# Attention over 1,601 keys on one core: key rows seven apart, paired key reads, one piece of maxima rows, new slots, V evacuated by ACT

### Which function is being tuned?

```python
x = x + xattn(layernorm(x), ctx, ctx, mask, ...)     # x: 32 x 64 x 128, ctx: 32 x 1601 x 128, 16 heads of 8
x = x + linear_attn(layernorm(x), ...)
x = x + moe_ffn(layernorm(x), ...)                   # 8 experts, the best 2 weighted

def xattn(query, key, value, mask, Wq, bq, Wk, bk, Wv, bv, Wo, bo):
    q, k, v = heads(query @ Wq.T + bq), heads(key @ Wk.T + bk), heads(value @ Wv.T + bv)
    scores = einsum('bhqd,bhkd->bhqk', q, k) / sqrt(8)
    scores = where(mask, scores, 1e-9)               # the mask is all true here
    attn = softmax(scores)
    return einsum('bhqk,bhkd->bhqd', attn, v) merged @ Wo.T + bo
```

### What does the change do?

Rows of a slot lie 7 partitions apart from partition 8 on, where they lay 8 apart from partition 2 on. The six reads of a batch's keys go through two semaphores, and a read is issued once the one two before it has landed. The six rows of maxima (three bf16 parts for two heads) come out of one matmul group as partitions 0 to 5, are evacuated by one ScalarE instruction in place of four, and are put into six query rows seven apart by a new transfer (`move_m`). V is evacuated by ScalarE, where VectorE did it. Positions of the pieces in the tables are new, and in a position where VectorE has both, reduction steps come before `norm_o`.

```diff
-MROW0 = 2
-M_ROWS = ((0, 2), (32, 33), (64, 66), (96, 97))
+ROW0, ROW_STEP = 8, 7
+M_PARTS = 3
+M_SLICE = slice(49, 85, 7)
...
-MISC = {-39: ("k", 0), -35: ("k", 1), -34: ("k", 2), -31: ("k", 3), -20: ("v", 0), -14: ("v", 1), -12: ("v", 2),
-        -11: ("v", 3), -4: ("m", 0), 16: ("o", 0)}
-MAX_AT = {-18: (0, 1), -16: (2, 3), -15: (4, 5), -13: (6, 7), -11: (8, 9), -10: (10, 11), -8: (12, 13), -6: (14, 15)}
-EVAC_M = {-4: (0, 1), -3: (2, 3)}
+MISC = {-39: ("k", 0), -35: ("k", 1), -33: ("k", 2), -31: ("k", 3), -21: ("v", 0), -16: ("v", 1), -11: ("v", 2),
+        -10: ("v", 3), -4: ("m", 0), 24: ("o", 0)}
+MAX_AT = {-17: (0, 1), -15: (2, 3), -14: (4,), -13: (5,), -12: (6, 7), -10: (8, 9), -9: (10,), -8: (11, 12),
+          -7: (13, 14), -6: (15,)}
-LOADS = {-46: "ctx", -28: "k_write", -26: "k_read"}
+LOADS = {-48: "ctx", -28: "k_write", -26: "k_read", -4: "m_rows"}
...
-            return slice(MROW0 + j, P, 8)
+            return slice(ROW0 + j, ROW0 + j + 15 * ROW_STEP + 1, ROW_STEP)
...
                 for j, part in enumerate(K_OF_SLOT):
+                    if j >= 2:
+                        sp.wait_ge(kst_in[j % 2], b * 48 + 16 * (j // 2))
                     src = k_scr[part, :, :, :, 0:SK].rearrange("a r p n -> (a r) p n")
-                    sp.dma_start(kst[buf][rows_of(j), :, 0:SK], src).then_inc(kst_in, 16)
+                    sp.dma_start(kst[buf][rows_of(j), :, 0:SK], src).then_inc(kst_in[j % 2], 16)
+
+            def move_m(b, queries):
+
+                sp.wait_ge(mrow_evac, b + 1)
+                sp.dma_start(queries[M_SLICE, :, :], mrows[:, :, :]).then_inc(m_in, 16)
...
-                for n in parts:
-                    lo, hi = M_ROWS[n]
-                    last = nc.scalar.activation(queries[lo:hi, :, :],
-                                                misc[lo:hi, :].rearrange("m (p q) -> m p q", q=SQ), ACT.Copy)
+                if not first:
+                    act.wait_ge(m_in, b * 16)
+                nc.scalar.activation(mrows[:, :, :], misc[0:2 * M_PARTS, :].rearrange("m (p q) -> m p q", q=SQ),
+                                     ACT.Copy).then_inc(mrow_evac, 1)
+
+            def evac_v(b, g):
+                ...
+                nc.scalar.activation(
+                    v[b % 2][0:n, t0:t1, :, 0:2 * DH],
+                    misc[0:n, 0:(t1 - t0) * P].rearrange("k (t p c) -> k t p c", p=NPAIR, c=2 * DH),
+                    ACT.Copy).then_inc(v_evac, 1)
...
                         if t == 0:
-                            pe.wait_ge(mrow_evac, b + 1)
+                            pe.wait_ge(m_in, b * 16 + 16)
```

More of the change, by code:

```diff
@@ L25 @@
 NSLOT = 6
-MROW0 = 2
-M_ROWS = ((0, 2), (32, 33), (64, 66), (96, 97))
-M_COL = (0, 1, 32)
+ROW0, ROW_STEP = 8, 7
+M_PARTS = 3
+M_SLICE = slice(49, 85, 7)
 KS = 1664
@@ L219, in all_true @@
         return eng.value_load(self.keep["flag_i"][0:1, 0:1]) == 1
-MISC = {-39: ("k", 0), -35: ("k", 1), -34: ("k", 2), -31: ("k", 3), -20: ("v", 0), -14: ("v", 1), -12: ("v", 2),
-        -11: ("v", 3), -4: ("m", 0), 16: ("o", 0)}
-MAX_AT = {-18: (0, 1), -16: (2, 3), -15: (4, 5), -13: (6, 7), -11: (8, 9), -10: (10, 11), -8: (12, 13), -6: (14, 15)}
-EVAC_M = {-4: (0, 1), -3: (2, 3)}
+MISC = {-39: ("k", 0), -35: ("k", 1), -33: ("k", 2), -31: ("k", 3), -21: ("v", 0), -16: ("v", 1), -11: ("v", 2),
+        -10: ("v", 3), -4: ("m", 0), 24: ("o", 0)}
+MAX_AT = {-17: (0, 1), -15: (2, 3), -14: (4,), -13: (5,), -12: (6, 7), -10: (8, 9), -9: (10,), -8: (11, 12),
+          -7: (13, 14), -6: (15,)}
 SPLIT_M = -5
-LOADS = {-46: "ctx", -28: "k_write", -26: "k_read"}
+LOADS = {-48: "ctx", -28: "k_write", -26: "k_read", -4: "m_rows"}
 FIRST = -26
 TILES = NB * KT
-LAST = TILES + 4
+LAST = TILES + 12
 PRIMED = (("k", 0), ("k", 1), ("k", 2), ("k", 3), ("v", 0), ("v", 1))
@@ L288, in cross_attention @@
         mrest = sb("mrest", [P, NPAIR], F32)
-        mparts = sb("mparts", [P, 4, 2, 64], BF16)
+        mparts = sb("mparts", [P, 4, 2 * M_PARTS], BF16)
+        mrows = sb("mrows", [2 * M_PARTS, NPAIR, SQ], BF16)
+        mzero = sb("mzero", [2 * M_PARTS, NPAIR, SQ], BF16)
         oT = sb("oT", [P, 2 * P], F32)
@@ L299, in cross_attention @@
         picked = kst_flat[2][:, 2048:2048 + 4 * MW].bitcast(F32).rearrange("p (c n) -> p c n", c=2)
-        m_ones = kst_flat[1][:, 4096 + 3 * TOK:4096 + 3 * TOK + P]
+        m_ones = kst_flat[1][0:2 * M_PARTS, 4096 + 3 * TOK:4096 + 3 * TOK + 2 * P].rearrange("m (h k) -> m h k", h=2)
         score = ctx.enter_context(nc.psum_tensor("score", [P, 2, 512], F32))
@@ L317, in cross_attention @@
         v_done, v_evac = sem("v_done"), sem("v_evac")
-        k_scr_in, kst_in, q_in, q_zero = sem("k_scr_in"), sem("kst_in"), sem("q_in"), sem("q_zero")
+        k_scr_in, kst_in, q_in = sem("k_scr_in"), [sem(f"kst_in{i}") for i in range(2)], sem("q_in")
+        m_in, m_zero, m_zeroed = sem("m_in"), sem("m_zero"), sem("m_zeroed")
         qc_zero, qe_in, sel_done = sem("qc_zero"), sem("qe_in"), sem("m_ones_done")
@@ L347, in rows_of, with keys_in @@
         def rows_of(j):
-            return slice(MROW0 + j, P, 8)
+            return slice(ROW0 + j, ROW0 + j + 15 * ROW_STEP + 1, ROW_STEP)
         def queries_of(b):
             return qc[:, :, b * SQ:(b + 1) * SQ]
+        def keys_in(eng, b):
+            for part in kst_in:
+                eng.wait_ge(part, b * 48 + 48)
         def sync_program(sp):
@@ L375, in write_k @@
                 if not first:
-                    sp.wait_ge(kst_in, b * 96)
+                    for part in kst_in:
+                        sp.wait_ge(part, b * 48)
                 sp.wait_ge(k_split, b * 4 + 4)
@@ L414, in sync_program @@
                         b = batch_at(pos, off)
-                        if b is None or b == 0 or (what == "ctx" and b < NB3):
+                        if b is None or (b == 0 and what != "m_rows") or (what == "ctx" and b < NB3):
                             continue
@@ L419, in sync_program @@
                             load_ctx(b, b % NB3)
+                        elif what == "m_rows":
+                            move_m(b, queries_of(b))
                         elif what == "k_write":
@@ L433, in body @@
                         sp.wait_ge(score_ready, b * KT)
-                        sp.wait_ge(q_zero, b)
                     else:
@@ L437, in body @@
                     load_qe(b)
+                    sp.dma_start(qe[M_SLICE, :, :], mzero[:, :, :]).then_inc(m_zeroed, 16)
                     for a in range(2):
@@ L447, in body @@
                         read_k(b, 0)
+                    move_m(b, qe)
                 later()
@@ L476, in split_k @@
                 nc.gpsimd.tensor_tensor(part(LO), krest[:, 0:w], part(MID), ALU.subtract).then_inc(k_split, 1)
[L478 to L486, removed]
             pool.memset(qe[:, :, :].rearrange("m p q -> m (p q)").bitcast(F32), 0.0)
+            pool.memset(mzero[:, :, :].rearrange("m p q -> m (p q)").bitcast(F32), 0.0)
             query.gpsimd(pool)
@@ L506, in body @@
                     if known != 0:
-                        zero_qe(b * KT, b * NCH)
-                        pool.wait_ge(q_zero, b)
                         for j in range(NCH):
                             split_k(b, j, False)
[L512 to L516, removed]
+                pool.memset(m_ones[:, 0, :].bitcast(F32), 0.0).then_inc(sel_done, 1)
+                pool.memset(m_ones[:, 1, :].bitcast(F32), TWO_ONES).then_inc(sel_done, 1)
+                pool.wait_ge(sel_done, 2)
+                pool.memset(m_ones[0:M_PARTS, 0, :].bitcast(F32), TWO_ONES).then_inc(sel_done, 1)
+                pool.memset(m_ones[0:M_PARTS, 1, :].bitcast(F32), 0.0).then_inc(sel_done, 1)
                 batches(pool, body)
@@ L537, in evac_k, with evac_m @@
                     .then_inc(k_evac, 1)
-            def evac_m(b, parts, queries):
+            def evac_m(b, first):
                 act.wait_ge(mrow_done, b + 1)
-                for n in parts:
-                    lo, hi = M_ROWS[n]
-                    last = nc.scalar.activation(queries[lo:hi, :, :],
-                                                misc[lo:hi, :].rearrange("m (p q) -> m p q", q=SQ), ACT.Copy)
-                if parts[-1] == len(M_ROWS) - 1:
-                    last.then_inc(mrow_evac, 1)
+                if not first:
[3 more added lines that the diff above has]
+            def evac_v(b, g):
+                t0, t1 = VG[g]
+                n = keys_of(t1 - 1)
+                act.wait_ge(v_done, b * 4 + (g + 1))
+                if b >= 2:
+                    act.wait_ge(pv_done, (b - 2) * KT + t1)
+                nc.scalar.activation(
+                    v[b % 2][0:n, t0:t1, :, 0:2 * DH],
+                    misc[0:n, 0:(t1 - t0) * P].rearrange("k (t p c) -> k t p c", p=NPAIR, c=2 * DH),
+                    ACT.Copy).then_inc(v_evac, 1)
             act.wait_ge(w_in, 48)
@@ L572, in scalar_program @@
                         evac_k(item[1], item[2], False)
[L573 to L576, removed]
```

(35 more changed lines are left out.)

### Where does the old version spend its time?

One profiled execution on the slowest core, in us unless ns is written; L12 is line 12 of the kernel. 1 busy time (PEld: TensorE's weight loads), 2 busy tenths in 40 slices (PEclk: granted clock), 3 DMA queues, 4 the chain that ended last, 5 costly groups with the idle time before them and its releaser, 6 DMA issues. The chain is left out here.

```text
span 1404.5 us, 41426 instructions
## 1 busy us (share of the span) xinstructions
PE 1139.8 (81%) x18314; PEld 717.4 (51%) x18314; DVE 811.6 (58%) x1432; ACT 695.8 (50%) x863; POOL 522.9 (37%) x630
## 2 busy tenths in 40 slices
PE   3427888888888888888788888888867479999997
PEld 1203555545445545555454554555545356777775
DVE  7526666756666767776566666666726884111114
ACT  1203566655665656665466655556563413333332
POOL 6274444444434454344344444445006821000001
PEclk7557999999999999999899999999998788999999
DMA  5659556765566665676655667555301000010000
GB/s 201 190 161 220 131 145 171 170 166 130 133 161 161 160 168 131 179 163 147 163 131 147 172 150 164 149 131 142 73 3 33 0 1 1 16 31 15 15 15 30
DMA packets 61139, 164.05 MB, mean 117 GB/s; under 512 B 6177, under 2 KB 17057, under 8 KB 60833
## 3 DMA queue, kind: packets, MB, share of 16 engines
q1 hardware_dynamic: 60960, 161.44, 45.5%
HBM read 117.88 MB, written 43.54 MB: 115 GB/s over the span
## 5 line engine op out<-in xcount | busy, mean ns | idle before, releaser
L601 DVE TENSOR_REDUCE mx<-maxps 128x2 f32<-128x802 f32 (+1 forms) x512 | 483.1, 986 | 221.9 <-PE maxps L749 220.2
L565 ACT ACTIVATE probs<-score 128x1024 f32<-128x1024 f32 (+1 forms) x416 | 425.4, 1023 | 283.5 <-PE score L768 282.3
L785 PE MATMUL pvps<-probs,v 128*17 128x128 f32 x6656 | 279.5, 284 | 38.9 <-issue 36.2
L768 PE MATMUL score<-qc,kst 64*128 64x64 bf16 x6656 | 178.9, 195 | 83.7 <-ACT probs L565 55.2
L471 POOL CAST kparts<-kf 128x400 bf16<-128x400 f32 (+1 forms) x128 | 66.7, 521 | 477.3 <-ACT kf L536 471.5
L768 PEld LDWEIGHTS score<-qc,kst 64*128 64x128 bf16 x6656 | 127.6, 98 | 202.6 <-ACT probs L565 124.6
L785 PEld LDWEIGHTS pvps<-probs,v 128*17 128x17 f32 x6656 | 151.2, 99 | 66.8 <-issue 40.4
L749 PE MATMUL maxps<-kst,qc 64*64 64x401 bf16 (+1 forms) x2048 | 155.2, 363 | 23.3 <-DVE mx L601 12.8
L727 PE MATMUL misc<-ctxT,wk 128*128 128x400 f32 (+1 forms) x252 | 135.9, 624 | 34.4 <-ACT kf L536 19.4
L536 ACT ACTIVATE kf<-misc,bk 128x400 f32<-128x400 f32 (+1 forms) x126 | 74.9, 594 | 144.5 <-PE misc L727 107.7
L1335 ACT ACTIVATE hT<-ps_up 128x512 f32<-128x512 f32 x128 | 76.0, 597 | 139.2 <-PE ps_up L1450 139.1
(11 more groups left out here) (159 smaller groups left out, 751.9 us busy)
## 6 DMA issues: line engine op xcount, KB each, us to landing
kst<-k_scr SPq DMA_DIRECT2D x192, 400.2 KB, 8.6
k_scr<-kparts SPq DMA_DIRECT2D x32, 1200.8 KB, 4.6
ctxT<-in_ctxT SPq DMA_DIRECT2D x32, 800.5 KB, 12.3
kst<-in_mask SPq DMA_DIRECT2D x1, 3202.0 KB, 13.3
q_scr<-kst SPq DMA_DIRECT2D x6, 384.0 KB, 11.9
qc<-q_scr SPq DMA_DIRECT2D x6, 384.0 KB, 8.1
wup<-in_w_up SPq DMA_DIRECT2D x8, 256.0 KB, 2.7
wdn<-in_w_dn SPq DMA_DIRECT2D x8, 256.0 KB, 3.1
```

Source lines behind the costliest of these rows:

```text
L565: nc.scalar.activation(probs[tile % NPR][0:n, :], score[0:n, :, :].rearrange("k a c -> k (a c)"), ACT.Exp).then_inc(exp_done, 1)
L601: nc.vector.tensor_reduce(mx2[:, chunk, 2 * quad:2 * quad + 2], maxps[s % 2][:, :, 0:MCH[chunk][1]], AX.X, ALU.max).then_inc(max_red, 1)
L768: last = nc.tensor.matmul(score[0:n, a, pair * SQ:(pair + 1) * SQ], kst[buf][rows, pair, t * P:t * P + n], queries[rows, pair, :], start=T ...
L785: last = nc.tensor.matmul(pvps[32 * g:32 * g + VW, r * P:(r + 1) * P], v[p][0:n, t, pair, :], moving[:, pair, :, :], start=(t == 0 and r = ...
```

### How fast was the old version?

| what | value |
|---|---|
| median of 3 runs | 1405.35 us (1401.94 to 1413.39) |
| profiled execution: its own time, its span | 1406.25 us, 1404.5 us |
| TensorE (PE) busy | 1139.8 us, 81% |
| VectorE (DVE) busy | 811.6 us, 58% |
| ScalarE (ACT) busy | 695.8 us, 50% |
| GpSimd (POOL) busy | 522.9 us, 37% |
| granted TensorE clock, 500 to 600, 600 to 700, 700 to 800 us | 1.00, 0.92, 0.98 |
| DMA share, the same three stretches | 0.64, 0.66, 0.58 |
| all transfers | 164.05 MB |
| the queue for instructions (q8) | 141 packets, 2.31 MB |

### What happened to the run time?

Change in run time: -9.6%.

The kernel after takes 1273.19 us (median of 4 runs, 1271.3 to 1275.08) where the kernel before took 1409.37 us in the same session: a ratio of 0.9038, 95% interval 0.8987 to 0.9089. That is 136 us less, outside the forecast range.

A forecast was written before the change was run, and what follows sets the result against it. The prediction took TensorE to set the pace of the attention's steady part, busy some 85%. It took 45 us of shortened stops off 1405 us, counting nothing for exponentials, to reach 1360 us, range 1305 to 1412.

The forecast's parts named there:

- the mechanism of the stops: TensorE in the attention's steady part: instructions arrive late while six key reads and a ctx load share the DMA engines.
- late instructions: Inferred reason for TensorE's nine "issue" stops between 500 and 800 us, 21.6 us there and 61 us over 850 us.
- Two reads in flight should shorten these stops; I count half, 45 us.: TensorE's "issue" stops in the attention's steady part: two key reads in flight were to save 45 us.
- stops and clock together: TensorE's "issue" stops and the lower granted clock after them, in the attention's steady part: maybe worth 90 us.
- The nine stops it counted: TensorE's stops put down to "issue" between 500 and 800 us: 21.6 us in all, each 2 to 3 us.
- I count this as nothing gained: TensorE's 46 us of waiting for exponentials: ScalarE loses 1.8 us of maxima work per batch, gains 2.4 us of V copies.
- The way to slower that was named: Key reads: three pairs need 22.5 us against 20.4, TensorE waits 2.1 us per batch, about 1470 us; slower by over 1%: 0.18.

### Why was the prediction wrong?

The forecast was faster, 1360 us with a range of 1305 to 1412 us; 1273.19 us was measured. The direction was right, and so was the mechanism of the stops; two terms were sized too small, the second because its mechanism was wrong.

**The main cause, as measured.** TensorE stopped about once per batch for up to 3.0 us in the middle of its work, between two blocks of its program of 254 recorded instructions, while six key reads and a ctx load behind them kept the DMA engines 93% busy. Each of 25 stops ended 2.3 to 3.1 us after a packet of the instruction queue started, so the prediction's "late instructions", an inference there, are shown. After four of nine stops the granted clock fell (0.79 of 2.4 GHz over the 8 us behind a stop of 3.00 us). With two reads in flight as the only change, the kernel before went from 1415 to 1327.26 us and its 54 us of stops between 150 and 900 us fell to 1.4 us. With six reads in flight and rows eight apart put back into the kernel after, it took 1362.77 us, and 60 us of stops were back. So stops and lower clock cost some 90 us, and the change takes nearly all of it away (1.2 us of stops are left).

**The step that failed: "Two reads in flight should shorten these stops; I count half, 45 us."** The prediction had the right price for stops and clock together, 90 us, and then halved it without a row that says half. All of it came: with two reads in flight as the only change, 88 us. Put right alone, this step gives 1405 - 90 = 1315 us, still inside the range; the rest is the second step. (The nine stops it counted were 1.2 to 3.0 us long, not 2 to 3 us each, and a tenth stood in a row for exponentials.)

**The second step that failed: waiting for exponentials, "I count this as nothing gained".** The sum there set three evacuations of maxima rows less (1.8 us of ScalarE per batch) against four V copies more (2.4 us), as if each us of ScalarE cost the same. What a microsecond cost depended on where it stood. Before, two pieces in a row, 1.19 us, stood ahead of an exponential that TensorE needed next. With the maxima rows in one piece (one evacuation and a transfer in place of four evacuations) as the only change the kernel took 1378.33 us, 37 us less than 1415, and TensorE's wait for exponentials fell from 39.3 to 5.4 us (150 to 900 us), while its wait for VectorE's reductions rose from 6.7 to 19.3 us. Whether the V copies cost something is not shown by itself: with V back on VectorE and the old positions in the kernel after, the wait for exponentials is 6.2 us, with both new 18.0 us. But with both old TensorE waits 34.2 us for reductions and keys, where it waits 17.1 us for reductions and parts of the maxima with both new, and the kernel is at 1281.85 us, some 9 us slower, hardly more than the runs' spread. New positions and V by ScalarE were not run apart, so which of them pays and which costs is open. The two single parts, 88 and 37 us, give 125 of the 136 us; what makes the other 11 us, with the 9 us above among the candidates, is open.

**What the prediction did not price: rows seven apart.** It named no effect of the spacing. With six reads in flight, rows seven apart alone held the kernel after at 1271.92 us. With rows eight apart and two in flight it took 1281.91 us. With six in flight and rows eight apart, 1362.77 us. The two parts are two ways to the same end, not two gains to be added.

**The way to slower that was named** was three pairs of 7.5 us each, too slow for nine positions, for about 1470 us. (That sum, 1405 us and 2.1 us for each of 32 batches, keeps all of the stops; with half of them kept, as the sentence says, it would be 1427 us.) Its 7.5 us was taken between the shortest and the median landing of reads that shared the engines six at a time. In pairs a read lands in 4.2 us (seven apart) or 4.9 us (eight apart), half or a little more of the 8.6 us of before. With the new positions keys were late only at eight apart, 6.3 us in 750. With the old ones, where a batch's first maxima step comes one position sooner, they were late 12.1 us at seven apart and 8.8 us at eight apart in the kernel before, so the way was real, but short. The new transfer of the maxima rows made no wait of TensorE that the profile lists.

### What carries over to other kernels?

A stop put down to "issue" in the middle of a group with all its operands there is worth two readings: the count of instructions between two such stops, which here was a multiple of 254, and the start of the packets of the instruction queue, which here lay 2.3 to 3.1 us ahead of each stop's end. Together they showed that the program itself came late, while other transfers kept the DMA engines near full. Here fewer transfers in flight, or rows spread so that the same bytes kept the engines less busy, removed nearly all of the stops and the lower clock behind them; try each alone, since the second may add nothing. And price a short instruction by what stands behind it: here four ScalarE instructions per batch, in two pairs of 1.2 us, stood ahead of exponentials that TensorE needed next, and putting one in their place was worth 37 us net, while 2.1 us per batch of V copies, put on ScalarE together with new positions, made the kernel no slower.

### What did the runs show of the hardware?

- In the 14 us from the issue of a batch's six key reads on, the DMA engines were 95% busy at 187 GB/s with rows eight partitions apart, and 86% busy at 233 GB/s with rows seven apart.
- TensorE's instructions came late at borders of 254 recorded instructions when the engines were near full, 93 to 95% busy: stops of up to 3.6 us. With six reads at a spacing of seven, 86% busy, stops were at most 1.5 us; with two in flight, 67% busy in the kernel after, none was over 0.4 us (rows eight apart, in the kernel before: one of 1.0 us).
- Each of the 25 stops of the kernel before between 150 and 900 us ended 2.3 to 3.1 us after a packet of the instruction queue started. That such a packet waits in the DMA engines behind the reads' packets is argued from this; the trace has a packet's start, and not when it was asked for.
- A stop of 3.00 us was followed by 8 us at a mean granted clock of 0.79, and four of nine stops were followed by a lower clock, so a stop can cost more than its length: 60 us of stops went with some 90 us of time.
